# A grouped-norm, 13x13-convolution and mixing kernel: set-up and tail rearranged, fused units moved one strip later

## The diff under test

- wf, the first static weights, is loaded before the second half of strip 0's raw rows; taps and the mixing constants go from ScalarE's queue to SyncE's, behind them.
- ScalarE scales wf before it normalises strip 0; VectorE makes the odd (XS) columns straight from raw rows, and the rest of the normalising comes after the first w_lo and z_lo.
- GpSimd waits for strip 1's z_lo (z_ready 2) before it makes the JAB sums.
- 14 matmuls of constants (WARM), whose result nothing reads, run ahead of strip 0.
- Tile statistics, joins and JAB weights change places; no unit is fused in strip 2, and 12, 14, 14 and 8 in strips 3 to 6.
- The last strip is stored by units, the 48-channel part from SyncE's queue and the 16-channel part from ScalarE's.
- Raw rows of strip 4 are loaded ahead; image 1's statistics chains and x_mix's steps sit at other products of their strips.

```diff
--- before.py
+++ after.py
@@ -87,7 +87,8 @@
 FUS_BANKS = 2
 
 
-FUSE_STEP = (NQ, 0, NQ, 3 * NQ // 2, 3 * NQ // 2, NQ)
+FUSE_STEP = (0, 0, 0, 12, 14, 14, 8, 0, 8, 12, 12, 8)
+X_SLOTS = {2: (5, 6, 8), T + 2: (1, 2, 5)}
 FUSE_FIRST, FUSE_LATER = 5, 2
 
 CONST = (("ag", 128), ("az", 128), ("ac", 128), ("ones", 128), ("w1", HID), ("b1", HID), ("w2", NT * HID), ("b2", NT), ("delta", ATT),
@@ -113,10 +114,10 @@
 
 def fusions(s):
 
-    first = sum(FUSE_STEP[p % T] for p in range(1, s))
+    first = sum(FUSE_STEP[:s])
     after = [[] for _ in range(NK)]
-    n = FUSE_STEP[s % T] if s else 0
-    k0 = FUSE_FIRST if s % T == 2 else FUSE_LATER
+    n = FUSE_STEP[s]
+    k0 = FUSE_FIRST if s == T + 2 else FUSE_LATER
 
     k1 = NK if s < S - 1 else NK - 2
     for i in range(n):
@@ -149,9 +150,10 @@
 STAT_ORDER = list(range(TILES)) + [14, 15, 16, 17, 18, 19, 24, 25, 20, 21, 26, 27]
 
 EDGES = [s for s in range(S) if s % T in (0, T - 1)]
-BEFORE = 3, 7, 11
-A_CHUNKS = {(2, 4): (0,), (2, 5): (1,), (2, 6): (2,), (2, 7): (3,), (2, 8): (4, 5)}
-STATS = {(4, 3): 1, (4, 7): 1, (5, 3): 2, (5, 7): 2, (6, 3): 3, (6, 7): 3}
+BEFORE = 2, 7, 7
+WARM = 14
+A_CHUNKS = {(2, 6): (0,), (2, 7): (1,), (2, 8): (2, 3), (3, 0): (4, 5)}
+STATS = {(4, 7): 1, (5, 0): 1, (5, 3): 1, (5, 6): 1, (6, 2): 1, (6, 4): 1, (6, 6): 1, (6, 8): 1, (7, 1): 1, (7, 3): 1, (7, 5): 1, (7, 6): 1}
 
 
 def build(nc, x, wbase, lkflat, consts, tap, out):
@@ -235,6 +237,7 @@
         att_loaded = [sem(f"att_loaded{k}") for k in range(CHUNKS)]
         raw_loaded = [sem(f"raw_loaded{k}") for k in range(2)]
         rest_loaded = [sem(f"rest_loaded{k}") for k in range(2)]
+        last_stored = sem("last_stored")
         rest_cleared = sem("rest_cleared")
         const_loaded = sem("const_loaded")
         mix_loaded = sem("mix_loaded")
@@ -287,6 +290,7 @@
         x_bias = sem("x_bias")
         z_norm = sem("z_norm")
         z_top = sem("z_top")
+        z_cleared = sem("z_cleared")
         z_mid = sem("z_mid")
         z_left = sem("z_left")
         z_cols = sem("z_cols")
@@ -327,6 +331,15 @@
             eng.dma_start(out_v[image, k, ch, TA * tile:TA * tile + TA, :],
                           xr[part, load_of(i) % R, :].rearrange("c (p n) -> c p n", p=TA)).then_inc(x_stored[i % STORES], 16)
 
+        def store_unit(eng, n, part, ch):
+
+            eng.wait_ge(out_ready, NQ * (S - 1) + n + 1)
+            u = unit_at(S - 1, n)
+            image, tile = divmod(TPS * (S - 1) + u // TA, TILES)
+            at = HALF * (u % TA)
+            eng.dma_start(out_v[image, :, ch, TA * tile + u % TA, :],
+                          xr[part, load_of(TILES * image + tile) % R, at:at + HALF]).then_inc(last_stored, 16)
+
         def load_chunk(eng, image, k):
 
             if image and k >= 3:
@@ -424,15 +437,17 @@
 
             for k in range(CHUNKS):
                 load_chunk(sp, 0, k)
-            load_raw(sp, 0, (1,))
             n_edge, n_base = 2 * 4 * 256, 2 * 2 * 256
             for e in range(2):
                 sp.dma_start(wf[:, 2 * e, 0:4:3, :], wbase[:, n_edge + 512 * e:n_edge + 512 * e + 512]
                              .rearrange("p (b n) -> p b n", b=2)).then_inc(mid_loaded, 16)
+            load_raw(sp, 0, (1,))
             sp.dma_start(ef[:, 0:3:2, :, :].rearrange("p e b n -> p e (b n)"),
                          wbase[:, 0:n_edge].rearrange("p (e n) -> p e n", e=2)).then_inc(edge_loaded, 16)
+            sp.dma_start(taps[:, :, :], tap.rearrange("p (n t) -> p n t", t=NT)).then_inc(taps_loaded, 16)
             sp.dma_start(m_base[:, :, :, :].rearrange("p e b n -> p (e b n)"),
                          wbase[:, n_edge + n_base:n_edge + 2 * n_base]).then_inc(base_loaded, 16)
+            sp.dma_start(cst[:, MIX:NCONST], consts[:, MIX:NCONST]).then_inc(mix_loaded, 16)
             for n in range(R + len(EARLY[0])):
                 if n == 1:
                     load_raw(sp, 1)
@@ -445,12 +460,13 @@
 
                     sp.wait_ge(static_low, 5)
                 load_x(n)
+            load_raw(sp, 4)
             for k in range(3):
                 load_chunk(sp, 1, k)
             for i in range(2):
                 load_rest(i)
             for s in range(S):
-                if 0 < s < S - 3:
+                if 1 < s < S - 3:
                     load_raw(sp, s + 3)
                 if s in (T - 1, T):
 
@@ -470,14 +486,12 @@
                     if n < len(LOADS):
                         load_x(n)
 
-            last_tiles = range(TPS * (S - 1), TPS * S)
-            for i in last_tiles:
-                sp.wait_ge(out_ready, units_until(i))
-                for part, k, ch in idt_parts + att_parts:
-                    store_part(sp, i, part, k, ch)
+            for n in range(NQ):
+                store_unit(sp, n, slice(0, XIDT), slice(ATT, C))
 
             for k in range(STORES):
-                sp.wait_ge(x_stored[k], 64 * (B * TILES // STORES))
+                sp.wait_ge(x_stored[k], 64 * len(range(k, TPS * (S - 1), STORES)))
+            sp.wait_ge(last_stored, 2 * 16 * NQ)
 
         def zero_edge_rows(s):
 
@@ -552,6 +566,7 @@
 
 
             nc.gpsimd.memset(rest[0:XIDT, :, :], 0.0).then_inc(rest_cleared, 1)
+            nc.gpsimd.memset(zx[:, XS, :, :], 0.0).then_inc(z_cleared, 1)
             pool.wait_ge(mags_ready, 1)
             nc.gpsimd.partition_all_reduce(magmax[:, :], mags[:, :], 128, MAX).then_inc(mags_max, 1)
             pool.wait_ge(mid_loaded, 32)
@@ -560,6 +575,7 @@
             nc.gpsimd.tensor_tensor(ef[:, XS, :, :], ef[:, XE, :, :], ef[:, XO, :, :], ALU.add).then_inc(edge_sums, 1)
             pool.wait_ge(edge_sums, 2)
             pool.wait_ge(mids_ready, 1)
+            pool.wait_ge(z_ready, 2)
             nc.gpsimd.tensor_tensor(eab, ef[:, :, 0:4:2, :], ef[:, :, 1:4:2, :], ALU.add).then_inc(edge_sums, 1)
             link(nc.gpsimd.tensor_tensor(wab[:, :, :, :], wf[:, :, 0:4:2, :], wf[:, :, 1:4:2, :], ALU.add), mids_ready)
             for s in range(2, S):
@@ -573,8 +589,6 @@
             act.dma_start(cst[:, 0:MIX], consts[:, 0:MIX]).then_inc(const_loaded, 16)
             act.dma_start(lk_all[:, :], lkflat).then_inc(lk_loaded, 16)
             load_raw(act, 0, (0,))
-            act.dma_start(taps[:, :, :], tap.rearrange("p (n t) -> p n t", t=NT)).then_inc(taps_loaded, 16)
-            act.dma_start(cst[:, MIX:NCONST], consts[:, MIX:NCONST]).then_inc(mix_loaded, 16)
 
             def scaled(dst, src, done):
 
@@ -670,21 +684,21 @@
                 nc.scalar.activation(hid[:, :], hpre[:, :], ACT.Gelu).then_inc(hidden_out, 1)
 
             att_root_of(0)
-            normalise(0, 0)
-            odd_columns(0)
-            act.wait_ge(z_mid, 1)
-            direct_high(0, XS)
-
             act.wait_ge(scale_ready, 1)
             act.wait_ge(edge_sums, 1)
             scaled(w_hi[:, JA, :, 0, 0, :], wf[:, :, 0, :], static_high)
             scaled(w_hi[:, JB, :, 0, 1, :], wf[:, :, 3, :], static_high)
-            act.wait_ge(z_cols, 1)
-            direct_high(0, XE)
-            direct_high(0, XO)
+            normalise(0, 0)
+            act.wait_ge(z_mid, 1)
+            direct_high(0, XS)
+
             hidden_of(0)
             act.wait_ge(edge_sums, 2)
             scaled(w_hi[:, JA, :, 1, :, :], ef[:, :, 0:4:2, :], static_high)
+            act.wait_ge(z_left, 1)
+            direct_high(0, XE)
+            act.wait_ge(z_cols, 1)
+            direct_high(0, XO)
             scaled(w_hi[:, JB, :, 1, :, :], ef[:, :, 1:4:2, :], static_high)
             for ix in (1, 0):
                 normalise(1, ix)
@@ -693,14 +707,15 @@
             mids_high_of(0, JA)
             mids_high_of(0, JB)
             direct_high(1, XS)
-            for ix in (1, 0):
-                normalise(2, ix)
+            normalise(2, 1)
+            act.wait_ge(z_left, 2)
+            direct_high(1, XE)
             act.wait_ge(z_cols, 2)
-            direct_high(1, XE)
             direct_high(1, XO)
+            normalise(2, 0)
+            share_direct(0)
             act.wait_ge(edge_sums, 3)
             scaled(w_hi[:, JAB, :, 1, :, :], eab, static_high)
-            share_direct(0)
             mids_high_of(0, JAB)
             odd_columns(2)
             place(0, 0)
@@ -722,24 +737,28 @@
                         if t == 0 and image:
                             mids_high_of(image, JB)
                         share(s)
-                    if k == 2 and t == 2:
-                        x_root_of(image)
-                    if k == 4 and s == T - 3:
+                    if s == T + 2 and k == 2:
+                        x_root_of(1)
+                    if k == 6 and s == T - 3:
                         att_root_of(1)
                     if k in (3, 4) and 0 < s < S - 2:
                         normalise(s + 2, 4 - k)
                     if k == 5 and 0 < s < S - 2:
                         odd_columns(s + 2)
+                    if s == 2 and k == 5:
+                        x_root_of(0)
                     if k == 4:
```

(68 more changed lines are left out.)

## The computation

```python
def layer(x):                       # x: 16 x 64 x 192 x 192, float32
    v = group_norm(x, G=32)         # over pairs of channels, per image
    F_att, F_idt = v[:, :16], v[:, 16:]
    pooled = F_att.mean(axis=(2, 3))
    k = (gelu(pooled @ w1.T + b1) @ w2.T + b2).reshape(B, 16, 3, 3)
    out_dk = per_channel_3x3(F_att, k)              # kernel made from the image
    out_lk = conv(F_att, lk_filter, 13x13, pad=6)   # 16 -> 16 channels, static
    out = concat([out_lk + out_dk, F_idt])
    return x + einsum('bchw,oc->bohw', out, fusion_w) + fusion_b
```

## Where the time went without the edit

| what | value |
|---|---|
| time, median of 3 (lowest to highest) | 345.28 us (345.12 to 345.42) |
| the profiled execution's time; span of its slowest core | 346.21 us; 344.4 us |
| spans of the 8 cores | 341.6 to 344.4 us |
| busy: PE, DVE, ACT, POOL | 300.0, 208.4, 165.5, 138.4 us |
| chain that ended last, PE's share | 84% |
| first convolution matmul of strip 0 | 36.31 us |
| spacing of the matmuls of 128x384 columns | 0.32 us from 36.58 to 41.06, then 0.165 us |
| static_low's first pair at VectorE (L820) | 32.41 to 36.17 us |
| the w_lo pair of the mids (L820), with GpSimd busy on L563, L564 | 47.51, 7.40 us |
| VectorE busy, 60 to 80 us | 20 of 20 us |
| start of POOL's L558 on cores 0, 3, 6 | 25.48, 26.19, 29.61 us |
| wf, from the first issue; landing after issue | 6.33 us; 13.7 to 14.6 us |
| store of out, from issue to landing | 3.5 us |

### One profiled run, no edit

The page is one execution under the profiler, slowest core; times in us unless marked ns, Lnnn a source line. Parts: engine busy times, 40 slices in busy tenths (PEclk is TensorE's granted clock), DMA queues, the critical chain, the costliest instruction groups (busy, mean ns, idle before and its releaser), DMA issues.

```text
span 344.4 us, 6758 instructions; the slowest of 8 cores (341.6 to 344.4 us)
## 1 busy us (share of the span) xinstructions
PE 300.0 (87%) x2670; PEld 246.9 (72%) x2670; DVE 208.4 (60%) x406; ACT 165.5 (48%) x194; POOL 138.4 (40%) x85
## 2 busy tenths in 40 slices
PE   0020799999999889999999999999999999999990
PEld 0020355555988768878988888999888888888870
DVE  2657989999578365475468788423543543443371
ACT  1017975393876451850862945749376061050020
POOL 3005052638735433597435661575533714000000
PEclk9999999999999999999999999999999999999998
DMA  7997994899527785599699999594058553443446
GB/s 165 260 288 129 205 193 81 149 220 225 72 58 198 187 160 146 151 205 226 185 203 182 263 199 239 146 181 61 2 138 208 138 135 96 116 129 103 116 114 183
DMA packets 42271, 55.58 MB, mean 161 GB/s; under 512 B 4352, under 2 KB 40192, under 8 KB 42240
## 3 DMA queue, kind: packets, MB, share of 16 engines
q1 hardware_dynamic: 41344, 54.09, 70.8%
q10 hardware_dynamic: 896, 1.06, 1.2%
HBM read 36.26 MB, written 18.87 MB: 160 GB/s over the span
## 4 chain that ended last, share of the span: by engine, by line
PE 84%; DMA 4%; DVE 4%; issue 3%; SPq 2%; POOL 1%; ACT 0%; DVEq 0%; ACTq 0%
PE conv L1127 51%; PE fus L1199 18%; PE conv L1153 12%; DMA wf<-in_wbase 4%; PE fus L1153 2%; DVE w_lo L820 1%; SPq L334 1%; DVE xr L932 1%; DVE a_stats L761 1%; POOL wf L558 1%; SPq L356 0%; PE conv L1199 0%; DVE y L910 0%; ACT w_hi L581 0%; SPq L430 0%
## 5 line engine op out<-in xcount | busy, mean ns | idle before, releaser
L1127 PE MATMUL conv<-z_hi,w_lo 128*128 128x192 f16 (+1 forms) x720 | 177.9, 247 | 0.0
L1127 PE MATMUL conv<-z_lo,w_hi 128*128 128x192 f16 (+1 forms) x720 | 177.9, 247 | 0.0
L1127 PE MATMUL conv<-z_hi,w_hi 128*128 128x192 f16 (+1 forms) x720 | 177.8, 247 | 0.0
L645 ACT ACTIVATE xr<-y 32x384 f32<-32x384 f32 x92 | 50.6, 549 | 111.5 <-DVE y L910 101.0
L1127 PEld LDWEIGHTS conv<-z_lo,w_hi 128*128 128x128 f16 x720 | 70.3, 98 | 12.4 <-issue 12.4
L1127 PEld LDWEIGHTS conv<-z_hi,w_hi 128*128 128x128 f16 x720 | 70.5, 98 | 7.4
L932 DVE SCALAR_TENSOR_TENSOR xr<-fus,bias,rest 128x384 f32<-128x384 f32 x94 | 56.7, 613 | 30.2 <-PE fus L1199 29.5
L1199 PE MATMUL fus<-xr,wx 128*128 128x384 f32 x188 | 72.1, 496 | 1.8 <-DVE xr L932 1.8
L1127 PEld LDWEIGHTS conv<-z_hi,w_lo 128*128 128x128 f16 x720 | 70.3, 98 | 0.0
L594 ACT ACTIVATE z_f<-z_f,shf,scl 64x2112 f32<-64x2112 f32 (+2 forms) x30 | 50.7, 1704 | 2.1 <-DVE shf L796 1.5
L768 DVE BATCH_NORM_STATS2 x_stats<-xr 96x6 f32<-96x512 f32 x72 | 43.6, 673 | 0.0
(11 more groups left out here) (119 smaller groups left out, 248.5 us busy)
## 6 DMA issues: line engine op xcount, KB each, us to landing
xr<-in_x SPq DMA_DIRECT2D x60, 288.0 KB, 7.7
out<-xr SPq DMA_DIRECT2D x48, 288.0 KB, 3.6
rest<-in_x SPq DMA_DIRECT2D x48, 96.0 KB, 2.8
out<-xr SPq DMA_DIRECT2D x48, 96.0 KB, 3.6
z_f<-in_x SPq DMA_DIRECT2D x32, 132.0 KB, 7.5
xr<-in_x SPq DMA_DIRECT2D x6, 384.0 KB, 11.1
att_in<-in_x SPq DMA_DIRECT2D x6, 384.0 KB, 9.2
xr<-in_wbase SPq DMA_DIRECT2D x1, 1024.0 KB, 16.7
```

The costliest lines, as they stand in the source:

```text
L645: last = nc.scalar.activation(dst, src, ACT.Copy)
L1127: ins = nc.tensor.matmul(dst[:, :, n0:n1], w, z[:, par, j, e, p:p + NR, n0 + m:n1 + m], start=(first and i == 0 and n == 0), stop=(last an ...
```

## A guess before measuring

TensorE was taken to set the time, almost without a gap, from 36.31 us to near 336.5 us, so gains lay only before or behind it: 345.3 - 3.6 (tail) - 1.8 (start) = 339.9 us, range 336.8 to 343.3.

## Timing with the edit

Slower: a run takes 10.9% more time than it did.

The changed kernel takes 384.77 us (383.03 to 385.81) against 345.35 us: a ratio of 1.109, 95% interval 1.098 to 1.121. It is slower by 39 us. One further run, in which the cores of one die show a lower granted clock, took 420.28 us; it is in the median, and neither in the range nor in the ratio.

What follows compares the result with a forecast made beforehand.

Steps and rivals of the forecast that it cites:

- The tail: Behind the last eviction: last strip's stores by units over two queues land near 340.8 us, 3.6 us less.
- The start: Ahead of TensorE's first convolution: earlier weights some 3 us forward, no slow pace, a wait between XS and XE; 1.8 us net.
- The first step: GpSimd's sum at 29.61 us, after 7.84 us unexplained, waits for late weights; earlier load brings it some 3 us forward.
- its other side: GpSimd's 7.84 us are its own stall; strip 0 later, holes before XE and at strip 2's statistics: 346.5 us; slower 0.07.
- The second step: Strip 0: normalising comes behind w_hi and first low parts, so XS starts earlier, XE and XO late; TensorE waits between.
- The slow pace: TensorE's start: 14 matmuls at 0.155 us extra each, 2.2 us, no longer paid.
- The mid-kernel: As many units fused by the end of strip 5, VectorE eased in strip 2; nothing taken for it.
- the next limit: At the start: the mids' w_lo pair, 7.40 us beside GpSimd, would limit next, and is freed by later JAB sums.

Runs made afterwards that it cites:

- only the early part of the change left: Changed kernel with stores by parts, both images' statistics chains, fused units and image 1's tile statistics put back, leaving what lies ahead of strip 2: 355.99 us, ratio 1.029.
- the kernel that cleared only SyncE's stop: Raw rows of strips 1 and 2 issued behind the first seven x tiles, against the 355.99 us kernel: 358.12 us, ratio 1.038.
- the JAB part put back: JAB sums and their w_lo alone put back as before, strip 0's preparation left changed, against the 355.99 us kernel: 354.51 us, ratio 1.024.

## Looking back

### Why the prediction was wrong

It forecast 339.9 us, and the kernel took 384.8. The main cause is how the last strip was stored: with its stores by parts again, and nothing else put back, the kernel took 363.2 us, and its ratio to the kernel before fell from 1.109 to 1.048, which is 21.1 us. With the statistics chains of both images moved back as well it was 1.047, 0.4 us less, which the scatter of the runs does not tell from nothing. With the fused units and image 1's tile statistics back too it was 1.029, another 6.4 us. With the old order of strip 0's preparation on top it was 1.002, another 9.3 us, and 346.4 us were left. These steps add up to the whole because each was taken on top of the one before; taken in another order, they could divide otherwise.

**The tail, forecast 3.6 us shorter, was 23.8 us longer.** The step was: each unit's store is one issue of some 0.7 us and lands 3 us later. It took issue time and landing from stores whose outer dimension was 48 or 16 channels and carried them over to a store that has the pair k, two entries, outside. The changed kernel's windows in the tail read (the last columns are granted clock, DMA share, GB/s)

```profile
360.00:370.00 10.00, 0.00 (x0) 0.00 (x0) 0.00 (x0) 0.00 (x0) 0.00 (x0) 0.50 0.13 50
```

A share of 0.13 is 2 of 16 engines. The same bytes in the same rows of 1536 bytes, from the same two queues, with the pair cut into two stores each, ran at some 210 GB/s, and the kernel took 359.5 us. "DMA: Bandwidth & Descriptors" of the Trainium skill, section "Why a DMA increments its semaphore by 16 and not by 1", states that a DMA uses the largest number of engines up to 16 that divides the slowest dimension of both sides. By that rule 96 partitions against 2 entries give 2 engines and 48 against 48 give 16; the trace's 0.13 agrees. The issue time was misjudged by the same step: SyncE stood 24.99 us over eight stores of 144 KB. That is 47 GB/s, about the pace at which the two engines moved them.

Was the idea of the tail right? In part. With the halved unit stores the cores ended 5.3 to 5.4 us behind their last eviction, and 7.2 to 7.6 us with stores by parts, so the idea was worth 2 us and not 3.6. The prediction had the last issue end 0.7 us behind the last eviction; it ended 3.2 us behind it, as SyncE needed 7.37 us for its sixteen issues. The kernel's time fell by 3.7 us between these two (363.2 and 359.5 us); what is more than 2 us lies ahead of the tail, where the unit stores changed nothing, and may be scatter, as the kernel with stores by parts took 360.9 to 365.4 us.

**The start, forecast 1.8 us earlier, was not earlier.** The first step was: GpSimd's sum waits for a late part of the weights, so loading them sooner helps. On the slowest core it started at 29.27 us, against 29.61 before, and on the 8 cores at 24.93 to 29.50 us against 25.48 to 29.61. With the sum moved ahead of the all-reduce it started at 19.72 us, released by the weights' landing, which shows that the 10 us in front of it were no wait for data. The pause then appeared in front of the all-reduce (13.48 us) and behind it (7.11 us). The prediction named a stall of GpSimd's own as its other side, and that side was the true one. "GPSIMD Engine Reference", section 2.1, of the Trainium skill states that the first call of a freshly loaded GpSimd kernel costs about 6 us, with no instruction in the profile. The pauses here are of that kind to look at, but longer, and 7.11 us of them stand before an ordinary operation; what GpSimd does in them no run here shows.

The second step was: with ScalarE's normalising behind w_hi, the first convolutions (XS) start earlier and only XE and XO come late. But ScalarE normalises ahead of XS's z_hi in the changed program too. It waited 9.38 us for the sum without other work, scaled w_hi, normalised for 2.38 us and made z_hi at 34.70 us. So w_lo was ready 1.6 us earlier than before, at 34.58 us, but XS's z_lo was the last to come, at 36.17, and TensorE started when it had started before. The wait between XS and XE, for which the prediction's sum leaves 3.4 us (3 + 2.2 - 1.8), was 0.9 us on this core.

**The slow pace, forecast as 2.2 us saved by the constant matmuls, was saved only in part.** They ran from 23.60 to 29.60 us; then TensorE idled 6.6 us. The granted clock read 1.00 while they ran and for some microseconds behind them, and it was down to 0.5, which is the 1.2 GHz level, before the first convolution. Nine convolutions then ran 0.32 us apart instead of 14, worth 0.8 us. On the one core where TensorE waited only 3.2 us behind the constants, the first twelve convolutions ran 0.17 us apart at a granted clock of 1.00; but a hole of 2.35 us followed there, and the slow pace came after it. So in this trace the full pace at the first convolution stands only where the wait behind the constants was short; no kernel that differs in the constants alone was run. (In the kernel before, the granted clock reads 1.00 over its slow matmuls as well, so there the pace shows in their spacing alone.)

**Strip 0's new order cost 9.3 us and was forecast as part of a gain.** What the prediction missed is what strip 0's raw rows hold: strip 1's go into the same buffer. Normalised behind the weights, strip 0's rows are in use until 37.9 us instead of 27.3, and the load of strip 1's stands in SyncE's queue for 21.7 us (11.6 before), ahead of the x tiles. From 30 to 40 us DMA moved 11 GB/s, where it had moved 193 (the changed kernel first, then the one before):

```profile
30.00:40.00 10.00, 3.66 (x12) 1.55 (x12) 7.54 (x9) 8.30 (x9) 2.83 (x2) 0.66 0.06 11
```
```profile
30.00:40.00 10.00, 3.69 (x12) 1.79 (x13) 9.64 (x13) 8.50 (x9) 4.42 (x2) 1.00 1.01 193
```

ScalarE then waits 2.65 and 6.57 us for raw rows:

```profile
44.86 4.34 ACT L608 ACTIVATE z_f<-z_f,shf,scl 64x2112 f32<-64x2112 f32 x2 [2.65 <-DMA z_f<-in_x]
...
59.44 2.16 ACT L608 ACTIVATE z_f<-z_f,shf,scl 64x2112 f32<-64x2112 f32 x1 [6.57 <-DMA z_f<-in_x]
```

VectorE's statistics of the x tiles, which take it 31 us between other work, begin that much later, and TensorE meets their end in strip 2. With only the early part of the change left the kernel took 355.99 us and TensorE waited 5.3 us there; with strip 0's preparation alone put back it took 346.40 us, the statistics began 7.9 us earlier and the wait was 1.6 us. In the prediction such a hole at strip 2's statistics stood only in its other side. How the 9.3 us divide between SyncE's stop and the orders of ScalarE and VectorE themselves stays open: both went back together, and the kernel that cleared only SyncE's stop put 4 MB of tiles ahead of the raw rows and took 358.1 us.

**The mid-kernel, forecast at nothing, cost some 6 us more.** The step was: as many units are fused by the end of strip 5, so nothing changes. The number was right, but the rate was not: 14 units instead of 8 in strip 5, with reloads of the residual behind x tiles that fill the same engines. A reload issued at 181.43 us took 12.73 us, TensorE waited 4.2 us for a bank to come free, and its clock fell:

```profile
192.00:194.00 2.00, 0.00 (x0) 0.00 (x0) 0.00 (x0) 0.00 (x0) 0.00 (x0) 0.74 1.04 297
194.00:196.00 2.00, 0.95 (x2) 0.68 (x3) 1.14 (x2) 0.00 (x0) 0.00 (x0) 0.50 1.06 389
196.00:198.00 2.00, 2.00 (x6) 0.88 (x5) 0.64 (x2) 0.00 (x0) 0.00 (x0) 0.50 0.66 242
```

With the units back this wait was gone, but image 1's tile statistics went back with them, and what the units alone cost was not measured.

The first theory after the result was wrong too: TensorE's two holes in strips 2 and 3 stood at the moved chains of statistics, and putting the chains back only moved the wait to the statistics' end.

What held: the mids' w_lo pair, 7.40 us beside GpSimd, took 1.95 us with the JAB sums later. It was not the next limit, though: with the JAB part put back the pair took 7.37 us again, and the kernel was no slower (354.5 against 356.0 us). The weights loaded earlier, the constant matmuls and the later JAB sums, the main parts left in the kernel of 346.4 us, together won nothing (ratio 1.0019, 0.9999 to 1.0039).

### What to carry to other kernels

Before a store or load is reshaped, look at the outermost dimension of both sides: a size of 2 in one of them kept these stores on 2 of 16 DMA engines, and a share of 0.13 in a stretch with work pending is the sign to look for. Before a reader of a buffer is moved later, ask which load waits to overwrite it and what stands behind that load in the same issuing queue. A hole in the bounding engine names the last link only: if putting that link back moves the hole and keeps the time, follow what feeds it.

### What the runs showed of the hardware

- A hole of 2.4 us in TensorE (104.9 to 107.3 us) was followed by a granted clock of 0.50 from 108 to 110 us and 0.74 to 112 us. By these two windows it cost some 1.5 us again behind itself (0.50 and 0.26 of 2 us each, an estimate).
- A change between ordinary GpSimd operations and the all-reduce came with a pause. Behind the all-reduce it was 8.5 to 14.7 us on the cores of all traces; with the sum ahead of it, 8.6 to 13.5 us stood in front of the all-reduce and 7.0 to 7.9 us behind it.
- An engine that issues stores is held up itself when the stores run on two engines: 3.1 us for each of eight, against 0.46 us for each of sixteen of half the size that spread out.
